# Four layer norms applied by ScalarE in place of VectorE, in a fused attention and FFN block

## The chip, the cores and the metric

The kernel runs on one core of one Trainium2 chip. The metric is device time in microseconds (us), the median of several executions. The engines are TensorE (PE, with its weight loads shown apart as PEld), VectorE (DVE), ScalarE (ACT), GpSimd (POOL) and SyncE (SP, which only issues DMAs here). Each engine runs its own instruction stream in order; streams wait for one another by semaphores.

## The reference

The input x is 8 sequences of 512 rows with 128 columns. With layernorm(v) = (v - mean) / sqrt(var + 1e-5) over the 128 columns, it computes

```
a = layernorm(x)
x = x + layernorm(attention(a) @ w_o)          # 16 heads of 64, masked softmax
h = layernorm(x)
x = x + layernorm(h @ W.T + b + h @ (up_aux @ lora_up @ lora_down @ down_aux).T)
```

The mask lets a row see its own segment of 64 rows and the rows at a distance of 4, 8, ... 256. So there are four layer norms for each sequence (called a batch here).

## The kernel before, in words

The work is cut into steps s. One step handles one pair of heads of one batch, so 8 steps make a batch and 64 make the whole; `Pos(i, s, lag)` says which pair an engine works on in a stage that lags by `lag` steps. All engines run `step` for the same s in the same order, each with its own part, and the stages of several pairs overlap:

- lag 5 (`LAG_Y`): TensorE projects the normed rows (`project`, L449 to L451) into the two PSUM banks `work0` and `work1`; ScalarE copies them to `y_sb` (L690, twice), makes a 16-bit `y_hi` (L694), and GpSimd the rest `y_lo` (L391).
- lag 6 (`LAG_S`): TensorE makes the scores (L472 the mask, then L455, L462). VectorE finds the row maxima (`turn`, `maxima`, `shifts`, L797 to L834), and a DMA writes them as a row into `y_lo`.
- lag 7: TensorE adds the shift to the scores; ScalarE takes the exponential (L710).
- lag 8: ScalarE makes the 16-bit `p_hi` (L699), GpSimd `p_lo` (L398).
- lag 9 (`LAG_PV`): TensorE multiplies with the normed rows (L499, L515) into `work0` and `work1`, ScalarE copies to `z_sb` (L705, twice), TensorE multiplies with `vo` (L524). VectorE divides and adds the even head to `att` (L778 to L789), ScalarE scales the odd one to `u_sb` (L720), GpSimd adds it (L404).

There are only two `work` banks. TensorE may write one again when the copy that reads it is done: project waits for `added` and `u_scaled`, the attention matmuls L499 wait for `y_copied`. The two score tiles alternate, so the first score matmul of a step (L472) waits for the exponential that ScalarE made in the step before.

A layer norm has three parts. VectorE takes the statistics (`norm_stats`, L759 and L763). GpSimd makes `rstd` as (var + eps) to the power -0.5 (`rsqrt`, L374 and L377). VectorE applies it, four instructions of 128 rows by 128 columns, each subtracting the mean and multiplying by rstd per row (L875 for the first norm, `norm_apply` L769 for the others). They stand at fixed steps. With the phase of a step as s modulo 8:

- `xn`, the first norm of the next batch: statistics at the end of phase 0, applied at the end of phase 2; transposed by TensorE (L554) in phase 4, where ScalarE and VectorE split it into 16-bit halves (L675, L676, L841, L843).
- `a_ln`: statistics at the end of phase 1, applied at the end of phase 2 behind xn; GpSimd adds the residual (`x_mid`, L421).
- `hid`: statistics of `x_mid` in phase 4, ahead of that step's maxima; applied at the end of phase 4; transposed (L560) in phase 6 for the FFN (L573), to which VectorE adds the bias (`ffn`, L854).
- `f_ln`: statistics at the end of phase 6, applied at the end of phase 7; GpSimd adds the residual (L432) and a DMA stores it.

The last three are the tail of a batch. The first tail begins in step 17, the last batch's tail runs after the last pair. Before step 5 there is a setup: weights are loaded, transposed and combined; the first batch's norm is in it, and the combined FFN weight and bias are copied by ScalarE (L740, L741) ahead of its first steps. Nothing but the order of the code and the semaphores orders the work.

Of the kernel before, what the change touches and what calls it, by code (L numbers as in the profile page):

```python
# [31 lines left out]
DIL = 4  # L32
# [6 lines left out]
P = 128  # L39
# [55 lines left out]
def dilated_attention_lora_block(nc, x, w_q, w_k, w_v, w_o, ffn_w, ffn_b, lora_down, lora_up, down_aux, up_aux, out):  # L95
# [14 lines left out]
    with ExitStack() as ctx:  # L110
# [52 lines left out]
        x_mv = sb("x_mv", [P, NP, 2])  # L163
        x_var = sb("x_var", [P, NP])
        x_rstd = sb("x_rstd", [P, NP])
        xn = sb("xn", [P, 8, D])
        xv_hi = [sb(f"xv_hi{i}", [P, 8, D], F16) for i in range(2)]
        xv_lo = [sb(f"xv_lo{i}", [P, 8, D], F16) for i in range(2)]
# [36 lines left out]
        t_mv = [sb(f"t_mv{i}", [P, DIL, 2]) for i in range(3)]  # L205
        t_var = [sb(f"t_var{i}", [P, DIL]) for i in range(3)]
        t_rstd = [sb(f"t_rstd{i}", [P, DIL]) for i in range(3)]


        w_loaded = sem("w_loaded")  # L210
# [9 lines left out]
        x_stats_ready = sem("x_stats_ready")  # L220
        x_var_ready = sem("x_var_ready")
        x_rstd_ready = sem("x_rstd_ready")
        xn_ready = sem("xn_ready")
        xn_class_ready = sem("xn_class_ready")
        xv_hi_ready = sem("xv_hi_ready")
# [39 lines left out]
        stats_ready = [sem(f"stats_ready{i}") for i in range(3)]  # L265
        var_ready = [sem(f"var_ready{i}") for i in range(3)]
        rstd_ready = [sem(f"rstd_ready{i}") for i in range(3)]
        a_ln_ready = sem("a_ln_ready")
        x_mid_ready = sem("x_mid_ready")
        hid_ready = sem("hid_ready")  # L270
# [74 lines left out]
        def _(pool):  # L345
# [21 lines left out]
            pool.affine_select(out=mask[:], in_=mask[:], compare_op=ALU.is_ge, fill=MASKED, base=SEG,  # L367
                               pattern=[[-1, P]], channel_multiplier=1).then_inc(const_ready, 1)

            def rsqrt(var, rstd, mv, ready, var_sem, rstd_sem, p):  # L370

                wait_batch(pool, ready, p, 1, 1)
                pool.sem_inc(pool_passed, 1)
                pool.tensor_scalar(var[:], mv[:, :, 1], 1.0, EPS, ALU.mult, ALU.add).then_inc(var_sem, 1)  # L374
                wait_batch(pool, var_sem, p, 1, 1)
                n = var.shape[1]
                pool.tensor_tensor(rstd[:], var[:], neg_half[:, 0:n], ALU.pow).then_inc(rstd_sem, 1)  # L377

            def step(i, s):
                p = Pos(i, s, LAG_TAIL)  # L380
                if p.g == GROUPS - 1 and p.valid(TOTAL):

                    wait_batch(pool, added, p, GROUPS, GROUPS)
                    wait_batch(pool, added_odd, p, GROUPS - 1, GROUPS - 1)
                    pool.tensor_tensor(att[p.par][:], att[p.par][:], att_odd[p.par][:], ALU.add).then_inc(att_ready, 1)
                p = Pos(i, s, LAG_Y)
                if p.valid(TOTAL):

                    wait_step(pool, y_hi_ready, p, 1, 1)
                    wait_step(pool, shifted, p, 1, -3)  # L390
                    pool.tensor_tensor(y_lo[p.s % 4][:].rearrange("d h p r x -> d (h p r x)"), y_sb[p.s % 2][:].rearrange("d h n -> d (h n)"),  # L391
                                       y_hi[p.s % 4][:].rearrange("d h p r x -> d (h p r x)"), ALU.subtract).then_inc(y_lo_ready, 1)
                p = Pos(i, s, LAG_SHIFT + 1)
                if p.valid(TOTAL):

                    wait_step(pool, p_hi_ready, p, 1, 1)
                    wait_step(pool, z_done, p, 1, -3)
                    pool.tensor_tensor(p_lo[p.s % 4][:], p32[p.s % 2][:], p_hi[p.s % 4][:], ALU.subtract).then_inc(p_ready, 1)  # L398
                p = Pos(i, s, LAG_PV)
                if p.g > 0 and p.valid(TOTAL):  # L400

                    wait_step(pool, u_scaled, p, 1, 1)
                    wait_batch(pool, added_odd, p, GROUPS - 1, p.g - 1)
                    pool.tensor_tensor(att_odd[p.par][:], att_odd[p.par][:], u_sb[p.s % 2][:], ALU.add).then_inc(added_odd, 1)  # L404
                p = Pos(i, s, 0)
                if p.g == G_STATS and p.valid(TOTAL):
                    rsqrt(x_var, x_rstd, x_mv, x_stats_ready, x_var_ready, x_rstd_ready, p)
                if p.g == G_XV and p.valid(TOTAL):

                    wait_batch(pool, z_done, p, GROUPS, -GROUPS)  # L410
                    wait_batch(pool, xv_hi_ready, p, 1, 1)
                    pool.tensor_tensor(xv_lo[p.par][:], xn[:], xv_hi[p.par][:], ALU.subtract).then_inc(xv_ready, 1)
                p = Pos(i, s, LAG_TAIL)
                if p.g == GROUPS - 1 and p.valid(TOTAL):
                    rsqrt(t_var[0], t_rstd[0], t_mv[0], stats_ready[0], var_ready[0], rstd_ready[0], p)
                p = Pos(i, s, LAG_TAIL + 1)
                if p.g == GROUPS - 1 and p.valid(TOTAL):

                    wait_batch(pool, a_ln_ready, p, 1, 1)
                    wait_batch(pool, res_loaded, p, 16, 16)  # L420
                    pool.tensor_tensor(x_mid[:], a_ln[:], x_res[:], ALU.add).then_inc(x_mid_ready, 1)  # L421
                p = Pos(i, s, LAG_TAIL + 2)
                if p.g == GROUPS - 1 and p.valid(TOTAL):
                    rsqrt(t_var[1], t_rstd[1], t_mv[1], stats_ready[1], var_ready[1], rstd_ready[1], p)
                p = Pos(i, s, LAG_TAIL + 5)
                if p.g == GROUPS - 1 and p.valid(TOTAL):
                    rsqrt(t_var[2], t_rstd[2], t_mv[2], stats_ready[2], var_ready[2], rstd_ready[2], p)
                p = Pos(i, s, LAG_TAIL + 6)
                if p.g == GROUPS - 1 and p.valid(TOTAL):

                    wait_batch(pool, f_ln_ready, p, 1, 1)
                    pool.tensor_tensor(x_out[:], f_ln[:], x_mid[:], ALU.add).then_inc(x_out_ready, 1)  # L432
# [232 lines left out]

        @block.scalar
        def _(act):
            def step(i, s):
                py, pm, ph, pv = (Pos(i, s, lag) for lag in (LAG_Y, LAG_SHIFT, LAG_SHIFT + 1, LAG_PV))
                p = Pos(i, s, 0)  # L670
# [40 lines left out]
                if pv.valid(TOTAL):  # L711

                    u = work[1][:].rearrange("q (r d) -> q r d", r=DIL)
                    to = att_odd[pv.par] if pv.g == 0 else u_sb[pv.s % 2]
                    wait_step(act, rden_ready, pv, HG, HG)
                    if pv.g > 0:

                        wait_batch(act, added_odd, pv, GROUPS - 1, max(pv.g - 2, 0))
                    for r in range(DIL):
                        last = act.activation(to[:, r, :], u[:, r, :], ACT.Copy, scale=rden[1][:, r:r + 1])  # L720
                    last.then_inc(u_scaled, 1)


            act.dma_start(w_sb[:], ffn_w).then_inc(f_loaded, 16)
# [30 lines left out]
        def _(dve):  # L755
            def norm_stats(tiles, src, stats, mv, step_sem, ready, p):

                for t in range(tiles):
                    dve.bn_stats(stats[:, t, :], src[:, t, :]).then_inc(step_sem, 1)  # L759
                wait_batch(dve, step_sem, p, tiles, tiles)  # L760
                dve.sem_inc(dve_passed, 1)
                for t in range(tiles):
                    last = dve.bn_aggr(mv[:, t, :], stats[:, t, :])  # L763
                last.then_inc(ready, 1)

            def norm_apply(to, src, n, ready, p):
                wait_batch(dve, rstd_ready[n], p, 1, 1)
                for r in range(DIL):
                    last = dve.tensor_scalar(to[:, r, :], src[:, r, :], t_mv[n][:, r, 0:1], t_rstd[n][:, r:r + 1], ALU.subtract, ALU.mult)  # L769
                last.then_inc(ready, 1)  # L770

            def add_even(p):
# [63 lines left out]
            def step(i, s):  # L836
# [26 lines left out]
                if p.g == G_STATS and p.valid(TOTAL):  # L863
# [2 lines left out]
                    wait_batch(dve, x_var_ready, p, 1, 0)  # L866
                    wait_batch(dve, xn_ready, p, 1, 0)
                    norm_stats(NP, x_in[p.par], x_stats, x_mv, x_stat_step, x_stats_ready, p)
                if p.g == G_NORM and p.valid(TOTAL):

                    wait_batch(dve, x_rstd_ready, p, 1, 1)
                    wait_batch(dve, xv_ready, p, 1, 0)
                    wait_batch(dve, xT_done, p, 1, 0)
                    for t in range(NP):
                        last = dve.tensor_scalar(xn[:, DIL + t, 1:D], x_in[p.par][:, t, 1:D], x_mv[:, t, 0:1], x_rstd[:, t:t + 1],  # L875
                                                 ALU.subtract, ALU.mult)
                    last.then_inc(xn_ready, 1)
                if p.g == G_XV and p.valid(TOTAL):

                    wait_batch(dve, xn_class_ready, p, 16 * NP, 16 * NP)  # L880
# [3 lines left out]
                if tail[0]:  # L884
# [2 lines left out]
                    dve.memset(att[pt[0].par][:, :, 0:1], 0.0).then_inc(added_zero, 1)  # L887
                    wait_batch(dve, added_zero, pt[0], 1, 1)
                    norm_stats(DIL, att[pt[0].par], t_stats[0], t_mv[0], stat_step[0], stats_ready[0], pt[0])
                if tail[1]:  # L890
                    norm_apply(a_ln, att[pt[1].par], 0, a_ln_ready, pt[1])
                if tail[3]:
                    norm_apply(hid, x_mid, 1, hid_ready, pt[3])
                if tail[5]:
                    wait_batch(dve, ffn_ready, pt[5], 1, 1)
                    norm_stats(DIL, ffn, t_stats[2], t_mv[2], stat_step[2], stats_ready[2], pt[5])
                if tail[6]:
                    norm_apply(f_ln, ffn, 2, f_ln_ready, pt[6])

            first_steps(step)  # L900

# [60 lines left out]
```

## Time and profile before

| | |
|---|---|
| median of 3 runs | 696.86 us (696.86 to 697.78) |
| the profiled execution | 697.42 us, its span 695.7 us |
| mean granted TensorE clock | 0.954 |
| busy share of the span | PE 89%, PEld 65%, DVE 82%, ACT 69%, POOL 72% |
| table loads on ScalarE | 1 |

Busy shares are means over the whole span. In the rows below, a line of the timeline begins with the start and the duration of a merged run of equal instructions, with their count behind the x; the idle time just before it and what ended that idle time stand in square brackets. Idle time of an engine that is not the bottleneck costs nothing. Times count from the span's start.

### The profile page before, as it was taken

To read this page: it belongs to the slowest core of one execution; us is meant where nothing else is said; L and a number is where in the kernel's file an instruction comes from. 1 tells how busy PE (TensorE), PEld (TensorE's weight loads), DVE (VectorE), ACT (ScalarE), POOL (GpSimd) and SP (SyncE) were. 2 spreads that over 40 slices of the span, in tenths; PEclk is the share of its full clock that TensorE was granted. 3 is DMA by queue.
4 is the path that set the end of the run, shared out by engine and by line. 5 is a ranking of instruction groups with operands and counts; after the bars stand their busy time and mean duration, and the time that the engine had idled before them with its cause. 6 is when DMAs were issued, how large, how long until landed. Compare 5 with 4: busy or idle time off the path is not lost.

```text
span 695.7 us, 21519 instructions
## 1 busy us (share of the span) xinstructions
PE 616.3 (89%) x8677; PEld 452.3 (65%) x8677; DVE 567.8 (82%) x1531; ACT 477.2 (69%) x740; POOL 503.2 (72%) x297
## 2 busy tenths in 40 slices
PE   3775999999999989998999999998999899997731
PEld 1743667777677767776777767776777677776631
DVE  1537797799989998999989998999899998899343
ACT  1044678887778877887788787887788678886520
POOL 2023677888788787887888878878788788886352
PEclk9759999999999999999999999999999999999785
DMA  5000000001001000100001100100010000000000
GB/s 159 1 0 17 2 17 3 2 18 32 3 2 33 24 11 3 32 18 17 2 2 34 32 4 2 33 21 14 2 33 18 17 3 2 18 17 3 2 31 15
DMA packets 14199, 12.14 MB, mean 17 GB/s; under 512 B 2223, under 2 KB 11668, under 8 KB 14100
## 3 DMA queue, kind: packets, MB, share of 16 engines
q1 hardware_dynamic: 13632, 10.62, 5.0%
q8 instruction: 68, 1.11, 0.7%
q14 instruction: 31, 0.25, 0.1%
q10 hardware_dynamic: 468, 0.15, 0.1%
HBM read 6.44 MB, written 2.10 MB: 12 GB/s over the span
## 4 chain that ended last, share of the span: by engine, by line
PE 51%; DVE 29%; issue 8%; ACT 8%; POOL 2%; DMA 1%; ACTq 0%; POOLq 0%; DVEq 0%
PE work L524 11%; PE score L455 7%; DVE blk_max L802 6%; DVE turned L797 6%; PE work L499 6%; PE score L462 5%; PE work L449 4%; PE work L515 4%; PE score L472 3%; PE work L451 3%; PE work L450 3%; DVE quad_max L810 2%; ACT p_hi L699 2%; DVE att L789 2%; PE work L573 2%
## 5 line engine op out<-in xcount | busy, mean ns | idle before, releaser
L398 POOL TENSOR_TENSOR p_lo<-p,p_hi 128x1536 f16<-128x1536 f32 x64 | 198.8, 3106 | 0.9 <-ACT p_hi L699 0.9
L391 POOL TENSOR_TENSOR y_lo<-y_sb,y_hi 128x1024 f16<-128x1024 f32 x64 | 136.6, 2135 | 60.8 <-ACT y_hi L694 60.7
L690 ACT ACTIVATE y_sb<-work 128x512 f32<-128x512 f32 x128 | 76.4, 597 | 91.6 <-PE work L451 88.3
L797 DVE STREAM_TRANSPOSE turned<-score 128x1536 f32<-128x1536 f32 x64 | 113.3, 1770 | 27.4 <-PE score L462 27.4
L524 PE MATMUL work<-vo,z_sb 128*128 128x128 f32 x1024 | 131.3, 281 | 3.5 <-ACT z_sb L705 3.5
L524 PEld LDWEIGHTS work<-vo,z_sb 128*128 128x128 f32 x1024 | 119.1, 191 | 10.6 <-ACT z_sb L705 5.6
L802 DVE TENSOR_REDUCE blk_max<-turned 128x48 f32<-128x1536 f32 x64 | 112.2, 1753 | 2.2
L404 POOL TENSOR_TENSOR att_odd<-att_odd,u_sb 128x512 f32<-128x512 f32 x56 | 81.6, 1457 | 29.8 <-ACT u_sb L720 29.7
L710 ACT ACTIVATE p<-score,g_max 128x1536 f32<-128x1536 f32 x64 | 98.6, 1541 | 2.5 <-PE score L462 2.4
L720 ACT ACTIVATE u_sb<-work,rden 128x128 f32<-128x128 f32 x224 | 63.8, 368 | 49.7 <-DVE rden L785 49.7
L699 ACT ACTIVATE p_hi<-p 128x1536 f16<-128x1536 f32 x64 | 94.0, 1468 | 0.0
L705 ACT ACTIVATE z_sb<-work 128x512 f32<-128x512 f32 x128 | 68.5, 583 | 10.7 <-PE work L499 6.4
L694 ACT ACTIVATE y_hi<-y_sb 128x1024 f16<-128x1024 f32 x64 | 67.6, 1057 | 2.0
L789 DVE SCALAR_TENSOR_TENSOR att<-work,rden,att 128x128 f32<-128x128 f32 x224 | 66.6, 339 | 2.0
L449 PE MATMUL work<-xC_hi,g_hi 128*128 128x512 f16 x128 | 50.8, 397 | 8.2 <-DVE xC_lo L843 5.7
L810 DVE TENSOR_REDUCE quad_max<-blk_max 32x48 f32<-32x48 f32 x256 | 49.1, 192 | 8.1
L499 PE MATMUL work<-p_hi,xv_hi 128*128 128x128 f16 x512 | 51.1, 223 | 3.4 <-POOL p_lo L398 1.9
L450 PE MATMUL work<-xC_hi,g_lo 128*128 128x512 f16 x128 | 50.0, 391 | 0.0
L451 PE MATMUL work<-xC_lo,g_hi 128*128 128x512 f16 x128 | 50.0, 391 | 0.0
L499 PE MATMUL work<-p_lo,xv_hi 128*128 128x128 f16 x512 | 50.0, 220 | 0.0
L499 PE MATMUL work<-p_hi,xv_lo 128*128 128x128 f16 x512 | 50.0, 220 | 0.0
L472 PE MATMUL score<-mask,ident_b 128*128 128x512 bf16 x128 | 39.6, 392 | 8.3 <-ACT p L710 5.0
(138 smaller groups left out, 1111.4 us busy)
## 6 DMA issues: line engine op xcount, KB each, us to landing
x_in<-_attn_hidden_states_dram SPq DMA_DIRECT2D x8, 256.0 KB, 3.0
xn<-xn SPq DMA_DIRECT2D x32, 64.0 KB, 2.3
x_res<-_attn_hidden_states_dram SPq DMA_DIRECT2D x8, 256.0 KB, 2.6
out_dram<-x_out SPq DMA_DIRECT2D x8, 256.0 KB, 2.1
y_lo<-shift SPq DMA_DIRECT2D x64, 2.0 KB
wq_sb<-in_L_attn_w_q_dram SPq DMA_DIRECT2D x1, 512.0 KB, 4.8
wk_sb<-in_L_attn_w_k_dram SPq DMA_DIRECT2D x1, 512.0 KB, 5.8
wv_sb<-in_L_attn_w_v_dram SPq DMA_DIRECT2D x1, 512.0 KB, 7.2
```

What stands on the lines that cost most here:

```text
L391: pool.tensor_tensor(y_lo[p.s % 4][:].rearrange("d h p r x -> d (h p r x)"), y_sb[p.s % 2][:].rearrange("d h n -> d (h n)"), y_hi[p.s % 4] ...
L398: pool.tensor_tensor(p_lo[p.s % 4][:], p32[p.s % 2][:], p_hi[p.s % 4][:], ALU.subtract).then_inc(p_ready, 1)
L404: pool.tensor_tensor(att_odd[p.par][:], att_odd[p.par][:], u_sb[p.s % 2][:], ALU.add).then_inc(added_odd, 1)
L449: pe.matmul(work[h][:], g_hi[:, head, :], xh, start=True, stop=False)
L499: last = pe.matmul(z[h][:, r, :], xv[p.par][:, r, :], pr[p.s % 4][:, col:col + P], start=h == first and n == 0 and r == 0, stop=h != first ...
L524: last = pe.matmul(work[h][:, r * P:(r + 1) * P], z_sb[p.s % 2][h][:, r * P:(r + 1) * P], vo[:, h * PAIRS_W + p.g, :], start=True, stop=True)
L690: act.activation(y_sb[py.s % 2][:, h, :], work[h][:], ACT.Copy).then_inc(y_copied, 1)
L699: act.activation(p_hi[ph.s % 4][:], p32[ph.s % 2][:], ACT.Copy).then_inc(p_hi_ready, 1)
L710: act.activation(p32[pm.s % 2][:], score[pm.s % 2][:], ACT.Exp, scale=exp_scale).then_inc(exp_ready, 1)
L789: last = dve.scalar_tensor_tensor(att[p.par][:, r, :], u[:, r, :], rden[0][:, r:r + 1], att[p.par][:, r, :], ALU.mult, ALU.add)
L797: dve.transpose(turned[:], score[p.s % 2][:]).then_inc(turned_ready, 1)
L802: dve.tensor_reduce(blk_max[:], turned[:].rearrange("q (b k) -> q b k", k=32), AX_X, ALU.max).then_inc(blk_max_ready, 1)
```

## The change

ScalarE applies all four norms. It has an instruction that computes function(scale * in + bias), and with the function Identity, scale = rstd and bias = -mean * rstd it gives the norm; scale and bias are read per row from memory. The new tiles `x_off` and `t_off` hold -mean * rstd. GpSimd makes them in `rsqrt`, two instructions of 4 columns behind the power, with a wait between. VectorE's four places are taken out. On ScalarE the norms stand at the end of the same steps, behind u_sb; they wait for `off_ready` in place of `rstd_ready`. Statistics, residual sums and all other work stay where they were.

```diff
@@ rsqrt on GpSimd
                 pool.tensor_tensor(rstd[:], var[:], neg_half[:, 0:n], ALU.pow).then_inc(rstd_sem, 1)
+                pool.tensor_scalar(off[:], mv[:, :, 0], -1.0, None, ALU.mult).then_inc(off_sem, 1)
+                wait_batch(pool, rstd_sem, p, 1, 1)
+                wait_batch(pool, off_sem, p, 2, 1)
+                pool.tensor_tensor(off[:], off[:], rstd[:], ALU.mult).then_inc(off_sem, 1)
...
@@ ScalarE
+            def norm_apply(to, src, n, ready, p):
+
+                wait_batch(act, off_ready[n], p, 2, 2)
+                for r in range(DIL):
+                    last = act.activation(to[:, r, :], src[:, r, :], ACT.Identity, bias=t_off[n][:, r:r + 1], scale=t_rstd[n][:, r:r + 1])
+                last.then_inc(ready, 1)
...
                     last.then_inc(u_scaled, 1)
+                if p.g == G_NORM and p.valid(TOTAL):
+
+                    wait_batch(act, x_off_ready, p, 2, 2)
+                    wait_batch(act, xv_ready, p, 1, 0)
+                    wait_batch(act, xT_done, p, 1, 0)
+                    for t in range(NP):
+                        last = act.activation(xn[:, DIL + t, 1:D], x_in[p.par][:, t, 1:D], ACT.Identity, bias=x_off[:, t:t + 1], scale=x_rstd[:, t:t + 1])
+                    last.then_inc(xn_ready, 1)
+                pn = Pos(i, s, LAG_TAIL + 1)
+                if pn.g == GROUPS - 1 and pn.valid(TOTAL):
+                    norm_apply(a_ln, att[pn.par], 0, a_ln_ready, pn)
+                pn = Pos(i, s, LAG_TAIL + 3)
+                if pn.g == GROUPS - 1 and pn.valid(TOTAL):
+                    norm_apply(hid, x_mid, 1, hid_ready, pn)
+                pn = Pos(i, s, LAG_TAIL + 6)
+                if pn.g == GROUPS - 1 and pn.valid(TOTAL):
+                    norm_apply(f_ln, ffn, 2, f_ln_ready, pn)
...
@@ VectorE
-            def norm_apply(to, src, n, ready, p):
-                wait_batch(dve, rstd_ready[n], p, 1, 1)
-                for r in range(DIL):
-                    last = dve.tensor_scalar(to[:, r, :], src[:, r, :], t_mv[n][:, r, 0:1], t_rstd[n][:, r:r + 1], ALU.subtract, ALU.mult)
-                last.then_inc(ready, 1)
...
-                if p.g == G_NORM and p.valid(TOTAL):
-
-                    wait_batch(dve, x_rstd_ready, p, 1, 1)
-                    wait_batch(dve, xv_ready, p, 1, 0)
-                    wait_batch(dve, xT_done, p, 1, 0)
-                    for t in range(NP):
-                        last = dve.tensor_scalar(xn[:, DIL + t, 1:D], x_in[p.par][:, t, 1:D], x_mv[:, t, 0:1], x_rstd[:, t:t + 1],
-                                                 ALU.subtract, ALU.mult)
-                    last.then_inc(xn_ready, 1)
...
-                if tail[1]:
-                    norm_apply(a_ln, att[pt[1].par], 0, a_ln_ready, pt[1])
-                if tail[3]:
-                    norm_apply(hid, x_mid, 1, hid_ready, pt[3])
...
-                if tail[6]:
-                    norm_apply(f_ln, ffn, 2, f_ln_ready, pt[6])
```

## Rows read from the trace of the kernel before

**Rows 1.** Busy time, share of the span and instructions of each engine.

```profile
PE 616.3 (89%) x8677; PEld 452.3 (65%) x8677; DVE 567.8 (82%) x1531; ACT 477.2 (69%) x740; POOL 503.2 (72%) x297
```

**Rows 2.** Chain that ended last, share of the span by engine.

```profile
PE 51%; DVE 29%; issue 8%; ACT 8%; POOL 2%; DMA 1%; ACTq 0%; POOLq 0%; DVEq 0%
```

**Rows 3.** By stretch: length, busy per engine, clock, DMA; phases 4 (untailed), 3, 4, 5.

```profile
98.66:109.16 10.50, 9.33 (x138) 6.85 (x137) 8.21 (x20) 8.14 (x13) 6.58 (x4) 1.00 0.01 2
463.85:472.77 8.92, 8.92 (x134) 6.40 (x133) 8.78 (x21) 7.15 (x11) 6.95 (x5) 1.00 0.09 24
472.77:484.41 11.64, 9.47 (x138) 6.84 (x137) 10.36 (x33) 8.14 (x13) 9.01 (x6) 1.00 0.03 7
484.41:493.19 8.78, 8.78 (x134) 6.48 (x133) 8.51 (x22) 7.17 (x11) 6.74 (x4) 1.00 0.01 3
```

**Rows 4.** Timeline of ScalarE, phase 3, then phase 5.

```profile
464.60 1.14 ACT L720 ACTIVATE u_sb<-work,rden 128x128 f32<-128x128 f32 x4 [0.81 <-DVE rden L785]
...
467.26 0.60 ACT L690 ACTIVATE y_sb<-work 128x512 f32<-128x512 f32 x1 [0.94 <-PE work L451]
...
484.90 1.14 ACT L720 ACTIVATE u_sb<-work,rden 128x128 f32<-128x128 f32 x4 [0.54 <-DVE rden L785]
...
487.67 0.60 ACT L690 ACTIVATE y_sb<-work 128x512 f32<-128x512 f32 x1 [0.94 <-PE work L451]
...
491.60 1.54 ACT L710 ACTIVATE p<-score,g_max 128x1536 f32<-128x1536 f32 x1
```

**Rows 5.** Groups by line and shape, ScalarE: count | busy, mean ns | idle before.

```profile
L690 ACT ACTIVATE y_sb<-work 128x512 f32<-128x512 f32 x128 | 76.4, 597 | 91.6 <-PE work L451 88.3
L694 ACT ACTIVATE y_hi<-y_sb 128x1024 f16<-128x1024 f32 x64 | 67.6, 1057 | 2.0
L720 ACT ACTIVATE u_sb<-work,rden 128x128 f32<-128x128 f32 x224 | 63.8, 368 | 49.7 <-DVE rden L785 49.7
L740 ACT ACTIVATE weffT<-score 128x128 f32<-128x128 f32 x1 | 0.3, 277 | 2.3 <-PE score L630 2.3
```

**Rows 6.** Timeline of VectorE, the shift of phase 1, then phase 2's end.

```profile
456.72 0.96 DVE L834 TENSOR_TENSOR shift<-neg_maxT 8x128 f16<-8x128 f32 x1
...
467.96 1.10 DVE L769 TENSOR_SCALAR a_ln<-att,t_mv,t_rstd 128x128 f32<-128x128 f32 x4
```

**Rows 7.** Timeline of TensorE, phase 4.

```profile
474.80 0.66 PE L554 MATMUL work<-ident,xn 128*128 128x128 f32 x4 [0.99 <-DVE att L789]
```

**Rows 8.** Timeline of GpSimd, first instruction of a norm's power.

```profile
459.33 0.19 POOL L374 TENSOR_SCALAR t_var<-t_mv 128x4 f32<-128x4 f32 x1 [1.79 <-DVE t_mv L763]
459.61 1.02 POOL L377 TENSOR_TENSOR t_rstd<-t_var,neg_half 128x4 f32<-128x4 f32 x1
```

**Rows 9.** Timeline of all engines in the setup.

```profile
15.61 1.11 PE L554 MATMUL work<-ident,xn 128*128 128x128 f32 x4
...
15.89 0.27 ACT L741 ACTIVATE bias<-score 128x128 f32<-128x128 f32 x1
...
19.32 0.45 PE L638 MATMUL score<-ident,wq_sb 128*128 128x128 f32 x1 [2.59 <-DVE xC_lo L843]
```

**Rows 10.** Timeline of the end, steps 68 to 72 and the last tail.

```profile
635.56 3.70 DVE L769 TENSOR_SCALAR hid<-x_mid,t_mv,t_rstd 128x128 f32<-128x128 f32 x3
...
638.25 2.05 PE L524 MATMUL work<-vo,z_sb 128*128 128x128 f32 x16
...
645.01 1.11 PE L560 MATMUL work<-ident,hid 128*128 128x128 f32 x4 [4.71 <-DVE att L789]
...
664.69 0.40 PE L499 MATMUL work<-p_hi,xv_hi 128*128 128x128 f16 x4 [1.90 <-POOL p_lo L398]
...
676.65 1.12 DVE L769 TENSOR_SCALAR a_ln<-att,t_mv,t_rstd 128x128 f32<-128x128 f32 x4 [1.53 <-POOL t_rstd L377]
```

**Rows 11.** By stretch, as Rows 3, of the end.

```profile
645.00:655.30 10.30, 8.75 (x97) 7.00 (x97) 1.82 (x6) 3.94 (x8) 4.45 (x2) 0.52 0.01 2
664.70:669.00 4.30, 4.23 (x87) 3.87 (x88) 2.25 (x7) 1.19 (x2) 2.43 (x2) 1.00 0.09 31
```

More of the change, by code:

```diff
@@ L165, in dilated_attention_lora_block @@
         x_rstd = sb("x_rstd", [P, NP])
+        x_off = sb("x_off", [P, NP])
         xn = sb("xn", [P, 8, D])
@@ L207, in dilated_attention_lora_block @@
         t_rstd = [sb(f"t_rstd{i}", [P, DIL]) for i in range(3)]
+        t_off = [sb(f"t_off{i}", [P, DIL]) for i in range(3)]
         w_loaded = sem("w_loaded")
@@ L222, in dilated_attention_lora_block @@
         x_rstd_ready = sem("x_rstd_ready")
+        x_off_ready = sem("x_off_ready")
         xn_ready = sem("xn_ready")
@@ L267, in dilated_attention_lora_block @@
         rstd_ready = [sem(f"rstd_ready{i}") for i in range(3)]
+        off_ready = [sem(f"off_ready{i}") for i in range(3)]
         a_ln_ready = sem("a_ln_ready")
@@ L368, in _, with rsqrt @@
                                pattern=[[-1, P]], channel_multiplier=1).then_inc(const_ready, 1)
-            def rsqrt(var, rstd, mv, ready, var_sem, rstd_sem, p):
+            def rsqrt(var, rstd, off, mv, ready, var_sem, rstd_sem, off_sem, p):
                 wait_batch(pool, ready, p, 1, 1)
@@ L406, in step @@
                 if p.g == G_STATS and p.valid(TOTAL):
-                    rsqrt(x_var, x_rstd, x_mv, x_stats_ready, x_var_ready, x_rstd_ready, p)
+                    rsqrt(x_var, x_rstd, x_off, x_mv, x_stats_ready, x_var_ready, x_rstd_ready, x_off_ready, p)
                 if p.g == G_XV and p.valid(TOTAL):
@@ L414, in step @@
                 if p.g == GROUPS - 1 and p.valid(TOTAL):
-                    rsqrt(t_var[0], t_rstd[0], t_mv[0], stats_ready[0], var_ready[0], rstd_ready[0], p)
+                    rsqrt(t_var[0], t_rstd[0], t_off[0], t_mv[0], stats_ready[0], var_ready[0], rstd_ready[0], off_ready[0], p)
                 p = Pos(i, s, LAG_TAIL + 1)
@@ L423, in step @@
                 if p.g == GROUPS - 1 and p.valid(TOTAL):
-                    rsqrt(t_var[1], t_rstd[1], t_mv[1], stats_ready[1], var_ready[1], rstd_ready[1], p)
+                    rsqrt(t_var[1], t_rstd[1], t_off[1], t_mv[1], stats_ready[1], var_ready[1], rstd_ready[1], off_ready[1], p)
                 p = Pos(i, s, LAG_TAIL + 5)
                 if p.g == GROUPS - 1 and p.valid(TOTAL):
-                    rsqrt(t_var[2], t_rstd[2], t_mv[2], stats_ready[2], var_ready[2], rstd_ready[2], p)
+                    rsqrt(t_var[2], t_rstd[2], t_off[2], t_mv[2], stats_ready[2], var_ready[2], rstd_ready[2], off_ready[2], p)
                 p = Pos(i, s, LAG_TAIL + 6)
```

## The prediction, made before the result was known

> **What bounds the kernel now.** I read the busy table first [rows 1]: TensorE is busy 89% of the span and VectorE 82%, ScalarE and GpSimd some 70%. That favours taking work from VectorE, but it is a mean. The chain of waits that ended last [rows 2] names two owners, TensorE with 51% and VectorE with 29%, so some stretches belong to one and some to the other. The busy time by step tells which [rows 3]; I cut it at the starts of TensorE's steps (the first of the two mask matmuls, L472). A step takes 8.78 us where TensorE has no gap. Two phases of the eight (step number modulo 8) go over that. Phase 4 takes 11.64 us, with TensorE busy for 9.47 and VectorE for 10.36. The same phase in the second batch, when no tail ran beside it, took 10.50. So VectorE's tail work costs phase 4 about 1.15 us, and this is what a lighter VectorE can win in a period. Phase 6 carries TensorE's own extra work, the transposes of hid and the FFN matmuls. The rest, phase 3 with 8.92 among them, stand on TensorE's 8.8.
>
> Then ScalarE's order of time [rows 4]. From the second y_sb copy (487.67 in phase 5) to the end of the exponential (491.60 + 1.54 = 493.14) it runs without a gap, and TensorE's next step, whose first matmul needs the exponential of the step before it, starts at 493.19. Here lies the point: this half of ScalarE's step is as tight as TensorE's. ScalarE is only 69% busy, but its free time is ahead of that second y_sb copy, and whatever overruns that room delays the next TensorE step one for one. The norms are put exactly into that room, behind u_sb.
>
> **What one group of four costs on ScalarE.** No row shows an ACTIVATE with two pointer operands. u_sb (one pointer, from PSUM, 128 columns) takes 368 ns; the plain copy of the same size takes 277 [rows 5], so a pointer costs 91. Four u_sb take 1.14 us together [rows 4], which puts their starts 0.257 us apart, an overlap of 0.11. SBUF as the source: y_hi takes 1057 ns for 1024 columns where PSUM copies, drawn through 277 at 128 and 597 at 512 columns, would take 1024, so 0.03 more [rows 5]. Together 368 + 91 + 20 to 30, about 0.48 us, with starts 0.37 apart: four push back what follows by 1.48 us and end 3 x 0.37 + 0.48 = 1.59 after their start. Bounds: 1.03 if second pointer and SBUF are free (0.257 apart), 1.92 if nothing overlaps (0.48 apart). I take 1.48, since each part has its own row. The Trainium skill (ScalarE: Activation LUTs, section What ACT_TABLE_LOAD costs) gives 93 ns for each pointer and an overlap of 93 ns between neighbours; the trace agrees on the first pointer, and no run here shows the second. By its figures the estimate is 1.54 us a group, and the sum below would be some 2 us higher.
>
> **The room.** In phase 5 u_sb ends at 486.04, the norm could start 0.11 earlier, the first y_sb copy needs 0.49 of ScalarE, and the second starts at 487.67: room 1.25 us [rows 4]. A single group therefore overruns by 0.23. That holds in phase 5 (hid, issued at the end of phase 4) and in phase 0 (f_ln, issued at the end of phase 7), whose rows repeat these. At the end of phase 2 ScalarE gets two groups, xn and a_ln. u_sb ends at 465.74 and the second y_sb copy stood at 467.26 [rows 4]: room 1.14, need 2.96, overrun 1.82. TensorE shows it as a wait ahead of L499, which needs the first y_sb copy to free its bank, and again at the next step's start.
>
> **What VectorE gives back.** In phase 2 xn and a_ln end at 469, where the next turned transpose follows at once [rows 6]; without them it starts when the scores are there. In phase 4 TensorE's transposes of xn wait 0.99 us for att on VectorE [rows 7]. The transpose is now early, and with step 3 itself 1.8 longer the wait goes. Late next is the round trip transposes, ScalarE's xC_hi, VectorE's xC_lo, which the tail-free step of 10.50 contains [rows 3]: gain 1.15. x_mid's statistics (1.3 us) stay on VectorE behind it, inside the slack that the vanished hid leaves.
>
> **GpSimd** gets two 4-column products after each power. The scaling by -1 costs what t_var does, 0.19 [rows 8]; the product of two tensors is bounded by that and by the power's 1.02; I take 0.2, with a 0.09 wait between: 0.48 us a norm. Most of it lands ahead of a y_lo that waits for y_hi anyway. Not in phase 0: there the power, the att sum, y_lo and p_lo run in a row, and VectorE's shift of phase 1 already took 0.96 us [rows 6], for 8 rows of 128. That lateness reaches u_sb of phase 2, where there is no room. Part of the 0.48 is taken back because VectorE, rid of f_ln, delivers x_mv earlier; I charge 0.2 a period, with ends 0 and 0.48.
>
> **Sum.** A period is 1.82 + 0.2 (phase 3) + 0.23 + 0.23 - 1.15 (phase 4) = +1.33 us; six full periods, steps 17 to 64, +8.0. Steps 10 (xn alone) and 66 (a_ln alone): +0.5. Start: today the transposes of xn begin at 15.61, long after xn; now ScalarE reaches xn only behind the bias copy that ends at 16.16, and the weights wait for xC_lo [rows 9]. 16.05 + 1.59 gives 17.64, so +2.1. End, three norms of the last batch with nothing beside them: a_ln took VectorE 1.12 us and waited for rstd [rows 10]; ScalarE 1.59 and GpSimd 0.48 more make 0.95 each, +2.9. Step 71: 664.69 waited for a p_lo that stands behind the power [rows 10]: +0.5. One large gain: at step 68 hid on VectorE dragged on to 639.2, three instructions taking 3.70 us, and TensorE then waited 4.71 us until 645.01 [rows 10]. Without it L560 comes as soon as att allows. The output matmuls before it end at 638.25 + 2.05 = 640.30, u_sb follows such an end by 0.49 (484.41 and 484.90), and the last att ends a little behind that start, about 640.9: -4.1. The 10.3 us that followed the wait ran at the lower clock level, 0.52 granted, 1.2 GHz, with TensorE busy 8.75 [rows 11]; at 2.4 GHz that work would be 4.4 shorter. The 1.90 pause before 664.69 was followed by the full level [rows 11], but the new pauses fall in a thinly filled stretch, so I take half, -2.2, ends 0 and -4.4.
> +8.0 + 0.5 + 2.1 + 2.9 + 0.5 - 4.1 - 2.2 = +7.7 us. The profiled execution took 697.42 us (span 695.7 and 1.7 around it), giving 705.1; the median of the runs is 0.56 lower, so the forecast is **704.5 us**, 1.1% slower.
>
> **Rivals.**
> - *Cheap pointers (not slower).* With the 0.257 spacing of u_sb a single group (1.03) fits the room, the double overruns by 0.92, and a period costs 0.92 + 0.2 - 1.15, about 0. Start +1.6, end norms 3 x 0.50, step 71 +0.5, steps 68 to 70 -6.3: -2.7, 694.2 us. It decides where the spacing is under 0.30. For it: u_sb's overlap; against: the 91 ns step between 277 and 368.
> - *ScalarE's lateness is swallowed.* If the tight run of rows 4 had slack that I don't see, only gains remain in the steps: 6 x -1.15, -6.3, and the same edges +5.5: -7.7, 689.2. The Trainium skill (Perfetto Trace Analysis, section Optimizing Scalar/DVE Operations) says that where DVE is saturated, moving work to Scalar may pay, and would have it so. Against it: 493.14 and 493.19.
> - *No overlap*, 1.92 a group: 2.70 + 0.2 + 2 x 0.67 - 1.15 = 3.09 a period, 18.5, and 1.3 + 2.4 + 3.8 + 0.5 - 6.3: +20.2, 717.1.
> - *The product costs as much as the power*: 0.8 more in each period, each end norm and step 71: 8.0 higher, 712.5.
> - *The new 1.8 us wait of phase 3 drops the clock*, 4.4 us each time as at 645: +26, 731. Against it: the 1.90 pause.
>
> **How the numbers follow.** Forecast 0.65, cheap pointers 0.08, swallowed 0.07, no overlap 0.07, dear product 0.08, clock 0.05. Its own range: 0.1 us on a group moves 30 groups' worth, 3 us; the clock 2.2; GpSimd 1.5: 700 to 709. 694 to 714 leaves out the swallowed case, the clock and no overlap, 0.19. A measurement here tells about 0.2% (1.4 us) from no change. Faster: 0.07 swallowed and most of the cheap case, 0.12; same: its rest and the forecast's low edge, 0.07; slower 0.81.
>
> **What would show it.** Right: norm groups on ScalarE with starts 0.37 us apart; phase 3 near 10.9 us with a wait of TensorE ahead of L499 put down to y_sb; phase 4 near 10.5; phases 5 and 0 near 9.0; the transposes of xn at 17.6 in the start; no 4.7 us wait before L560. Wrong: phases 3, 5 and 0 unchanged (ScalarE had slack), or spacing far from 0.37, or a lower granted clock inside the periods, or phase 4 still at 11.6 (then att was not what held it).

## The result, and the profile after

The changed kernel takes **710.29 us** (median of 5 runs, 709.4 to 710.92) beside 697.14 for the kernel before on the same chip (5 runs, 696.86 to 699.09): a ratio of 1.0186, interval 1.0165 to 1.0207. It is slower by 1.9% where 1.1% was forecast; 710.29 lies above the prediction's 700 to 709 for the forecast alone and inside its wider 694 to 714. Its profiled execution took 710.92 us with a span of 709.1.

The busy table and the first line of the chain of the changed kernel:

```profile
PE 618.1 (87%) x8677; PEld 455.9 (64%) x8677; DVE 519.6 (73%) x1403; ACT 523.0 (74%) x868; POOL 514.3 (73%) x361
...
PE 45%; DVE 24%; ACT 17%; issue 9%; POOL 2%; DMA 1%; ACTq 0%; POOLq 0%; DVEq 0%
```

Beside [rows 1, 2]: VectorE's busy time fell by 48 us and ScalarE's rose by 46, so the change does what it says. But in the chain VectorE fell by 5 points only, and ScalarE rose from 8% to 17%.

VectorE's busy time also held time in which it did no work. Two groups of the kernel before (count, then busy time, mean ns of one), then xn and a sum on GpSimd in its timeline:

```profile
L769 DVE TENSOR_SCALAR hid<-x_mid,t_mv,t_rstd 128x128 f32<-128x128 f32 x32 | 18.9, 646 | 1.5 <-POOL t_rstd L377 1.5
L769 DVE TENSOR_SCALAR a_ln<-att,t_mv,t_rstd 128x128 f32<-128x128 f32 x32 | 9.9, 368 | 1.5 <-POOL t_rstd L377 1.5
...
465.82 1.36 POOL L404 TENSOR_TENSOR att_odd<-att_odd,u_sb 128x512 f32<-128x512 f32 x1
465.98 2.06 DVE L875 TENSOR_SCALAR xn<-x_in,x_mv,x_rstd 128x127 f32<-128x127 f32 x4
```

The same instruction takes 0.33 us undisturbed. In steps 17 to 64 the first of each xn, hid and f_ln group took 1.29 to 1.38 us and ended 0.08 us behind the sum that GpSimd was making (att_odd); a_ln had no such neighbour. Of the 61 us that the four norms kept VectorE busy, some 26 were of this kind (estimate: 32 groups at the 1.10 us of an undisturbed one make 35).

The table by stretch, columns as in [rows 3], cut at TensorE's steps: phase 3 of the first period, of two later ones, then phases 4 and 5, and last the stretch behind the wait in the last period's phase 3.

```profile
163.45:174.71 11.26, 8.99 (x135) 6.41 (x133) 7.96 (x21) 9.99 (x19) 9.23 (x5) 1.00 0.09 25
475.43:488.12 12.69, 10.43 (x135) 7.49 (x134) 7.92 (x21) 10.21 (x19) 10.66 (x5) 0.87 0.08 23
553.65:566.33 12.68, 10.41 (x134) 7.44 (x133) 7.92 (x21) 10.21 (x19) 10.65 (x5) 0.87 0.08 22
488.12:498.50 10.38, 9.24 (x139) 6.87 (x137) 9.22 (x28) 8.14 (x13) 6.08 (x7) 1.00 0.01 3
498.50:507.53 9.03, 8.83 (x134) 6.50 (x133) 7.15 (x18) 8.46 (x15) 7.11 (x4) 1.00 0.01 2
559.65:564.40 4.75, 4.75 (x84) 3.72 (x84) 2.52 (x5) 3.67 (x5) 3.97 (x3) 0.64 0.12 34
```

Phase 4 gave back what was forecast (10.38, was 11.64), phase 5 overruns as forecast (9.03, was 8.78). Phase 3 shows two lengths. In the first period it is 11.26 at full clock. In the other five it is 12.64 to 13.00, and the granted clock is 0.87 over the step, 0.64 in the 4.75 us behind TensorE's wait.

ScalarE's timeline of that last phase 3, then TensorE's around its wait, then the same place in the first period:

```profile
554.83 1.14 ACT L735 ACTIVATE u_sb<-work,rden 128x128 f32<-128x128 f32 x4 [1.25 <-DVE rden L811]
555.85 1.64 ACT L743 ACTIVATE xn<-x_in,x_off,x_rstd 128x127 f32<-128x127 f32 x4
557.38 1.65 ACT L680 ACTIVATE a_ln<-att,t_off,t_rstd 128x128 f32<-128x128 f32 x4
558.92 1.07 ACT L705 ACTIVATE y_sb<-work 128x512 f32<-128x512 f32 x2
...
559.65 0.38 PE L507 MATMUL work<-p_hi,xv_hi 128*128 128x128 f16 x4 [1.86 <-ACT y_sb L705]
560.87 1.03 PE L463 MATMUL score<-y_lo,xC_hi 128*128 128x256 f16 x4
...
169.45 0.38 PE L507 MATMUL work<-p_hi,xv_hi 128*128 128x128 f16 x4 [1.86 <-ACT y_sb L705]
170.67 0.61 PE L463 MATMUL score<-y_lo,xC_hi 128*128 128x256 f16 x4
```

The two groups stand behind u_sb, y_sb behind them, and TensorE waits 1.86 us for its bank. TensorE's wait is the same in both periods; then the same four score matmuls take 1.03 us in one and 0.61 in the other. That is the clock, and it makes 12.65 of 11.26: 1.39 us a time.

Where the 13.4 us of span came from, with the step starts of both traces: up to step 6 +1.5, steps 17 to 64 +15.6, from step 69 to the end -3.8; the rest +0.2.

### The profile page after: what moved, and what is told of

Its sections match the earlier page's. It is cut to its first block, busy times and chain, and to the rows that moved or that the text cites. A ratio compares the mean times of both kernels' runs of the same rounds, so it can differ in the third digit from the quotient of the medians.

```text
span 709.1 us, 21615 instructions
## 1 busy us (share of the span) xinstructions
PE 618.1 (87%) x8677; PEld 455.9 (64%) x8677; DVE 519.6 (73%) x1403; ACT 523.0 (74%) x868; POOL 514.3 (73%) x361
## 4 chain that ended last, share of the span: by engine, by line
PE 45%; DVE 24%; ACT 17%; issue 9%; POOL 2%; DMA 1%; ACTq 0%; POOLq 0%; DVEq 0%
PE work L532 10%; PE work L507 7%; PE score L463 6%; DVE blk_max L828 5%; DVE turned L823 5%; PE score L470 4%; PE work L523 4%; ACT u_sb L735 4%; PE work L457 3%; ACT y_sb L705 3%; DVE att L815 2%; PE score L480 2%; ACT p_hi L714 2%; PE work L459 2%; PE work L458 2%
## 5 line engine op out<-in xcount | busy, mean ns | idle before, releaser
L705 ACT ACTIVATE y_sb<-work 128x512 f32<-128x512 f32 x128 | 74.1, 597 | 72.6 <-PE work L459 70.0
L412 POOL TENSOR_TENSOR att_odd<-att_odd,u_sb 128x512 f32<-128x512 f32 x56 | 79.9, 1427 | 25.1 <-ACT u_sb L735 25.0
L457 PE MATMUL work<-xC_hi,g_hi 128*128 128x512 f16 x128 | 50.8, 397 | 10.3 <-DVE xC_lo L869 5.4
L507 PEld LDWEIGHTS work<-p_hi,xv_hi 128*128 128x128 f16 x512 | 30.4, 98 | 30.5 <-issue 19.3
```

Source lines behind the costliest of these rows:

```text
L507: last = pe.matmul(z[h][:, r, :], xv[p.par][:, r, :], pr[p.s % 4][:, col:col + P], start=h == first and n == 0 and r == 0, stop=h != first ...
L705: act.activation(y_sb[py.s % 2][:, h, :], work[h][:], ACT.Copy).then_inc(y_copied, 1)
```

## The experiments

"Phase 3" stands below for the length of TensorE's step in that phase, as in [rows 3]; kernel before 8.93, changed kernel 11.26 or 12.65.

**relief: only what VectorE gives up.** The kernel before without the instructions that apply the four norms; the normed tiles hold constants, so this part of the computation is left out.

```diff
             def norm_apply(to, src, n, ready, p):
-                for r in range(DIL):
-                    last = dve.tensor_scalar(...)
-                last.then_inc(ready, 1)
+                dve.sem_inc(ready, 1)
```

> The kernel before, with VectorE's sixteen norm instructions a batch left out and nothing put in their place (the four norm tiles hold a constant). It prices what a lighter VectorE alone is worth. My theory: phase 4 falls from 11.64 to about 10.4, phases 1, 3 and 6 by 0.1 to 0.15 each, all others stay at 8.78, so some -1.6 us a period and -10 over six; TensorE's wait of 4.71 us ahead of L560 and the clock after it go (-7.6); the last batch's three norms themselves (-3.4). About 676 us. Rival (phase 4 is held by something else than VectorE): phase 4 stays at 11.6 and the time is near 686.

Measured 675.22, ratio 0.9675 (0.9638 to 0.9713). Phase 3 is 8.82, phase 4 10.35, phase 6 10.73, all others 8.78. In its profiled execution steps 17 to 64 are 9.7 us shorter and the part from step 69 on 11.0, both as expected. So VectorE's load was worth some 21 us; what ScalarE and GpSimd charge for taking it over is the rest of the way to 710.

**act_extra: only what ScalarE takes on.** The kernel before, and at the four places on ScalarE four ACTIVATEs from a constant tile into a scratch tile, with two pointers (the xn of the setup left out).

```diff
+                def dummy(k):
+                    for r in range(DIL):
+                        act.activation(junk[:, k, r, :], vo[:, r, :], ACT.Identity, bias=neg_half[:, 0:1], scale=neg_half[:, 1:2])
```

> The kernel before, VectorE's norms kept, and at the four places ScalarE also runs the same instructions (two pointer operands, 128 columns, SBUF to SBUF) from a constant tile into a scratch tile; no engine waits for them. It prices ScalarE's half alone. My theory (no slack behind ScalarE's room): phases 5 and 0 go from 8.78 to about 9.03, phase 3 from 8.92 to about 12.3 with a granted clock under 1 in it, and phase 4 falls to about 10.4 although VectorE is not relieved, since the longer phase 3 lets it catch up; +2.5 us a period, about 712 us. Rival (ScalarE's lateness is swallowed): 697. Rival (the loss comes from GpSimd's products or the new waits): 697 to 699.

Measured 701.97, ratio 1.0076 (1.0048 to 1.0104). The steps went as the theory has it and the end didn't. Phases 0 and 5 are 9.04. By stretch, phase 3 of two periods:

```profile
313.82:324.55 10.73, 8.86 (x135) 6.42 (x133) 9.93 (x27) 9.99 (x19) 8.24 (x5) 1.00 0.10 26
468.00:480.13 12.13, 10.27 (x134) 7.45 (x133) 9.90 (x27) 10.31 (x19) 9.65 (x5) 0.86 0.08 23
```

All six have the 1.86 us wait; four run at the lower clock and two don't, 1.4 us apart. Phase 4 is 10.35 here too, though VectorE has kept its norms: the longer step before it gives VectorE its time back. So the 1.15 of the prediction comes with relief or with a late step, and the two don't add. At the end, hid of step 68 took 2.15 us and TensorE's wait for the transposes was 1.82, where [rows 10] has 4.71. Most of the 4.71 was no price of VectorE's norm but of its meeting a p_lo on GpSimd: in the kernel before p_lo ran from 635.52 to 638.67, and one of hid's four instructions took 3.19 us beside it, from 635.56 to 638.75. The four instructions of that hid (shortest, median and longest in ns):

```profile
L769 DVE TENSOR_SCALAR hid<-x_mid,t_mv,t_rstd x4: 327/856/3190, 634.2 to 638.9; 128x128 f32<-128x128 f32 x4
```

Here shifted timing alone takes 2.9 of the 4.71 away, with VectorE's norms all in place; in relief, without them, the wait is 0.61. In the profiled execution (698.34 us) the part from step 69 on is 6.4 us shorter than before, and the two periods without the lower clock save 2.8: together the larger part of what it lacks to the expected 712.

**pool_extra: only GpSimd's two products.** The kernel before with them behind each power, read by nobody.

> The kernel before, and GpSimd also makes the two products of 4 columns for each norm; nobody reads them. It prices GpSimd's part alone. My theory: 0.5 us a norm; VectorE's shift of phase 1 grows from 0.96 to about 1.4 us, u_sb of phase 2 and phase 4 come 0.45 later; +0.45 a period and 2 at the end, about 702 us. Rival (dear product): over 706. Rival (all hidden): 697 to 698.

Measured 705.76, ratio 1.0115 (1.0084 to 1.0146): 1.39 us a period, three times what the theory said. Phase 3 is 9.33, phase 4 12.16, phase 6 11.16. On VectorE the shift of phase 1 takes 1.51 (0.96 in [rows 6]). In this setting the products are dear, though they take 0.5 us a norm. The shift of phase 2 is longer too, 0.72 for 0.28, and behind the two VectorE comes into phase 4 some 0.5 us later than in the kernel before, which is what phase 4 grew by; the last three experiments say why a shift is long. Phase 6 grew by 0.3, as did the shift of phase 4 (0.57 for 0.28); that link is not shown.

**xn_phase1: the two groups apart.** The changed kernel with xn one step earlier.

```diff
-                if p.g == G_NORM and p.valid(TOTAL):
+                if p.g == G_NORM - 1 and p.valid(TOTAL):
```

> The changed kernel with xn one step earlier on ScalarE (end of phase 1), so that no step has two groups. My theory: phase 3 falls from 12.65 to about 9.7 (one group, with u_sb 0.44 later than before), no dip of the granted clock in it, phase 2 rises by 0.25 to 9.05, phase 4 stays at 10.4; about -2.7 us a period, 695 to 696 us. Rival (what costs phase 3 is the wait for a_ln, x_mid or GpSimd, not the sum of two groups): phase 3 stays over 11 us and the time over 706.

Measured 693.88, ratio 0.9956 (0.9932 to 0.998). Phase 3 is 9.50 and phase 2 9.04, with the clock at 1.00 throughout. One word of code turns the loss of 1.9% into a gain of 0.4%: two groups of 1.54 us in one room of 1.25 was the fault.

**room: is the room 1.25 us?** The changed kernel with one of hid's instructions ahead of u_sb and three behind, and f_ln with a fifth.

> The changed kernel with two places altered, to measure the room itself. hid: one of its four instructions goes ahead of u_sb, where ScalarE waits 0.54 us for rden, three stay behind u_sb (3 x 0.385 = 1.16 us, under the room of 1.25). f_ln: a fifth, unused instruction behind the four. My theory (overrun = spacing times count, less 1.25, one for one): phase 5 falls from 9.03 to 8.78, phase 0 rises from 9.04 to 9.43; phase 3 stays. Rival (a fixed cost of the new wait or of GpSimd's products makes the 0.25): phase 5 stays at 9.03 and phase 0 moves by less than 0.2. The total says little, about 711 us.

One run, 711.12. Phase 5 fell to 8.78 and phase 0 rose from 9.04 to 9.43: 0.39 for one instruction. Three instructions, 1.16 us, fit the room and cost nothing; of the fourth 0.26 sticks out, and the fifth costs its whole 0.39.

**split2 and split1: where the clock starts to fall.** The changed kernel with two, and with one, of xn's instructions ahead of u_sb, where ScalarE waits anyway.

```diff
+                    for t in (0, 1):          # split1: (0,)
+                        last = act.activation(xn[:, DIL + t, 1:D], ...)
...
-                    for t in range(NP):
+                    for t in (2, 3):          # split1: (1, 2, 3)
```

> The changed kernel with two of xn's four instructions ahead of u_sb of phase 2, in the 1.25 us for which ScalarE waits for rden there; six stay behind it. It shortens TensorE's wait of phase 3 from 1.86 to about 1.1 us. If the dip of the granted clock needs the long wait, phase 3 falls from 12.65 to about 10.5 in all periods and the time to 698 or 699; if the dip comes with the shorter wait as well, phase 3 stays near 11.9 and the time near 706. If GpSimd's part set phase 3, nothing moves.

> The changed kernel with one of xn's four instructions moved ahead of u_sb, where ScalarE idles 1.25 us in phase 3; TensorE's wait ahead of L507 falls from 1.86 to about 1.5 us. With two ahead (split2) every period's phase 3 took 10.50 at a granted clock of 1.00; with none, five of six took 12.65 at a lower clock. Theory that the clock falls after a wait of some length (between the 1.1 of split2 and the 1.86 of the change): either phase 3 near 10.9 in all periods without a dip (the length decides above 1.5), or near 12.25 with a dip in most (it decides below 1.5). Rival, that the length of the wait isn't what decides: a mixture, some periods 10.9 and some 12.25. Whole time 702 without dips, 709 with them.

Measured 699.56 for split2, ratio 1.0042 (1.002 to 1.0064), and 701.37 in the one run of split1. TensorE's wait is 1.09 and 1.48 us, phase 3 10.50 and 10.87 in nearly all periods, and none of the twelve has a lower clock. Split1's first and last phase 3, by stretch:

```profile
163.37:174.25 10.88, 8.98 (x134) 6.41 (x133) 7.97 (x21) 9.90 (x19) 9.24 (x5) 1.00 0.09 26
545.95:556.82 10.87, 8.99 (x134) 6.41 (x133) 7.96 (x21) 9.91 (x19) 9.23 (x5) 1.00 0.09 26
```

One instruction of 0.385 us moved is worth 1.78 in each such period, 0.39 of it itself and 1.39 the clock. But the length of the wait alone doesn't decide. With waits of 1.86 us in phase 3 the clock fell in 14 of 18 places (changed kernel 5 of 6, room 5, act_extra 4). In off_dve, told below, waits of 1.79 to 1.90 us ahead of another matmul (L453) were followed by the lower level in 1 of 17 places, waits of 2.71 to 2.73 us there in 5 of 6. Two of its places, the first instruction behind each wait and then the 4.75 us from there:

```profile
169.46 0.39 PE L453 MATMUL work<-xC_hi,g_hi 128*128 128x512 f16 x1 [1.80 <-DVE att L834]
169.46:174.21 4.75, 4.75 (x90) 3.05 (x90) 3.09 (x7) 4.72 (x11) 3.20 (x3) 1.00 0.16 44
...
241.36 0.39 PE L453 MATMUL work<-xC_hi,g_hi 128*128 128x512 f16 x1 [2.72 <-DVE att L832]
241.36:246.11 4.75, 4.75 (x38) 2.71 (x38) 3.31 (x15) 3.97 (x10) 1.21 (x2) 0.64 0.21 56
```

Near the end, the 2.44 us wait at 674.82 of the changed kernel was followed by the full level (674 to 679 us: 1.00), as was the 1.90 of [rows 11]; but waits of 2.44 to 2.45 at the same place of the other kernels were followed by the lower level in five of eight. What tells these places apart stays open.

**spread, ahead3, off_dve, early_x: a version that pays.** Spread puts xn at the end of phase 1 and, of every group, one instruction ahead of u_sb and three behind; the first xn and the last batch's three norms stay on VectorE as in the kernel before. Ahead3 is spread with three of a_ln's ahead. Off_dve is spread with -mean * rstd made by one VectorE instruction in place of GpSimd's products. Early_x is ahead3 with x's statistics and power moved from the end of phase 0 to the end of phase 4 of the period before, and its load earlier still.

```diff
@@ off_dve, VectorE behind the maxima
+                        dve.scalar_tensor_tensor(off[:], mv[:, :, 0], -1.0, rstd[:], ALU.mult, ALU.mult).then_inc(off_sem, 2)
@@ early_x, VectorE and GpSimd
-                p = Pos(i, s, 0)
+                p = x_pos(i, s, 4)
                 if p.g == G_STATS and p.valid(TOTAL):
```

> What the runs so far point to: xn at phase 1, and of every group one instruction ahead of u_sb and three behind it, so that nothing overruns but phase 3 (where u_sb comes late); the first batch's xn and the last batch's three norms stay on VectorE, as in the kernel before. My theory: phases 0, 2 and 5 at 8.78, phase 3 near 9.1, phase 4 at 10.35, phase 6 at 10.73, about 74.1 us a period against 75.46 before; the setup as before; the end some 6 us shorter than before. About 682 us. Rival (ScalarE's tightness lies elsewhere): phases 0, 2 and 5 stay at 9.04 and the time at 689 or over.

> The version spread (685.11) with three of a_ln's four instructions ahead of u_sb in phase 2 in place of one. There u_sb waits 1.25 us for rden, which is time for three instructions of 0.385. If what holds phase 3 at 9.36 is ScalarE's overrun behind u_sb, two instructions less behind it bring it to about 8.8 to 8.95: six periods by 0.4 to 0.55, 682 to 683 us. Rival, that the lateness of VectorE's rden alone holds it: phase 3 stays at 9.3 to 9.4 and the time at 685.

> The version spread (685.11) with -mean * rstd made by VectorE, one instruction of 128x4 behind the maxima, in place of GpSimd's two products. If GpSimd's two products are what delays VectorE's shift of phase 1 (1.40 us where it took 0.96 before) and thereby u_sb of phase 2, the shift goes back to 0.9 to 1.0 and phase 3 falls from 9.36 to about 9.0: 682.5 to 683.5 us. Rival, that an instruction on VectorE, some 0.1 to 0.2 us with its wait for rstd, costs as much as it saves: 685 or more, with phase 3 at 9.3 or above.

> The version ahead3 (684.42) with x's statistics on VectorE and x's power and products on GpSimd at the end of phase 4 of the period before, in place of the end of phase 0 (the load of x two steps earlier still; the first two batches stay as they were). In ahead3 the shift of phase 1 on VectorE takes 1.40 us and ends 0.14 us behind a p_lo on GpSimd that started late because x's power, its products and the att sum stand ahead of it; in quiet phases the shift takes 0.28. Theory: VectorE's shift is held until GpSimd's p_lo ends, and this is what makes att late for TensorE (0.40 us wait in phase 3). Then the shift falls to about 0.3, phase 3 from 9.35 to 8.8 to 8.95, six periods 2.4 to 3.3 us, 681 to 682 us, if phases 4 to 6 keep their 10.35, 8.78 and 10.73. Rival: the shift's 1.40 comes from its own wait and phase 3 stays at 9.35, or the 1.7 us of GpSimd work now delay y_lo and p_lo of phase 5 and the shift there, and what phase 3 gains is lost in phases 5 and 6: 684 us or more.

| | median us | ratio to before (interval) | phase 3 |
|---|---|---|---|
| spread | 685.11 | 0.9846 (0.9806 to 0.9887) | 9.36 |
| ahead3 | 684.42 | 0.9822 (0.9786 to 0.9858) | 9.35 |
| off_dve | 747.79 | 1.0734 (1.0683 to 1.0786) | 10.2 to 10.8 |
| early_x | 680.81 | 0.9798 (0.9769 to 0.9828) | 8.78 |

Spread brought phases 0, 2 and 5 to about 8.8 as expected, and phase 3 only to 9.36. Ahead3's rival held: with ScalarE no longer late, phase 3 stayed. TensorE there waits for VectorE's att, which is late. Ahead3, GpSimd, VectorE and TensorE:

```profile
522.86 3.10 POOL L408 TENSOR_TENSOR p_lo<-p,p_hi 128x1536 f16<-128x1536 f32 x1
...
524.70 1.40 DVE L885 TENSOR_TENSOR shift<-neg_maxT 8x128 f16<-8x128 f32 x1
...
533.29 0.39 PE L459 MATMUL work<-xC_hi,g_hi 128*128 128x512 f16 x1 [0.40 <-DVE att L840]
```

The shift has 8 rows of 128 and takes 0.28 us in a quiet phase. Here it is issued inside p_lo and ends 0.14 us behind it. Off_dve failed for the same reason, and shows it most plainly. Its VectorE instruction has four columns. First its group of instructions (count, then busy time, mean ns of one, idle before), then rows of the timeline, first in the setup and then in a full step:

```profile
L909 DVE SCALAR_TENSOR_TENSOR t_off<-t_mv,t_rstd 128x4 f32<-128x4 f32 x21 | 46.2, 2201 | 3.1 <-POOL t_rstd L381 2.5
```

```profile
7.15 0.16 DVE L909 SCALAR_TENSOR_TENSOR x_off<-x_mv,x_rstd 128x4 f32<-128x4 f32 x1 [1.63 <-POOL x_rstd L381]
...
216.41 3.10 POOL L402 TENSOR_TENSOR p_lo<-p,p_hi 128x1536 f16<-128x1536 f32 x1
...
217.39 2.13 DVE L909 SCALAR_TENSOR_TENSOR t_off<-t_mv,t_rstd 128x4 f32<-128x4 f32 x1
```

Four columns take 0.16 us with nothing beside them on GpSimd and 2.20 us in the mean of the tail's norms: 217.39 + 2.13 is 219.52, and p_lo ends at 219.51. In all 28 places beside a p_lo the two ends lie within 0.03 us of each other. VectorE stands until GpSimd's instruction is over, then rden, att and TensorE are late by it: 62.7 us over spread, of which the six falls of the clock told above make some 8 (estimate, 1.39 each). The Trainium skill (SBUF — State Buffer, section SBUF: two separate sides) says that a VectorE instruction with two SBUF inputs and a GpSimd instruction that reads SBUF exclude each other for the whole instruction; these rows agree, 2.13 us for four columns.

Early_x takes away the cause. With x's power gone from ahead of it, p_lo of phase 1 runs from 520.39 to 523.50, and the shift comes after it (timeline of GpSimd and VectorE, then the table by stretch for phase 3):

```profile
520.39 3.11 POOL L418 TENSOR_TENSOR p_lo<-p,p_hi 128x1536 f16<-128x1536 f32 x1
...
523.71 0.28 DVE L896 TENSOR_TENSOR shift<-neg_maxT 8x128 f16<-8x128 f32 x1
```

```profile
530.84:539.62 8.78, 8.78 (x134) 6.48 (x133) 6.88 (x18) 8.42 (x15) 8.09 (x5) 1.00 0.12 32
```

Phase 3 is now without a gap on TensorE, and phases 4 and 6 kept their 10.36 and 10.74. This is the fastest version that computes everything, 2.0% under the kernel before. What the earlier power would give the kernel before, with its norms on VectorE, was not run.

## Why the prediction was right, and where it wasn't

The direction and the main mechanism held: ScalarE's room behind u_sb was what the change ran out of. The size was short by 5.8 us, and the step that failed is the clock, which the sum put at nothing inside the periods. It alone is 7.0 us; start and end came out 1.5 lower than forecast and hide part of it.

- **One group on ScalarE.** Forecast 1.48 us, starts 0.37 apart, 1.59 to its end. Measured 1.64 to 1.65 to the end and 0.385 apart: 1.54. So the group was 0.06 dearer than forecast. The higher estimate of 1.54 that stood beside it, by the Trainium skill's figures (ScalarE: Activation LUTs, section What ACT_TABLE_LOAD costs), was the better one.
- **Phases 0 and 5.** Forecast +0.23 each, measured +0.26 and +0.25 (8.78 to 9.04 and 9.03). The room experiment confirms the 1.25.
- **Phase 4.** Forecast -1.15, measured -1.27. Right in size; act_extra shows that the late step 3 alone would have given it.
- **Phase 3 at full clock.** Forecast +1.82 and 0.2 for GpSimd, measured +2.33. The larger part of the difference is GpSimd's: u_sb waits 1.25 us for rden where [rows 4] has 0.81, so 0.44 in place of 0.2; two groups at 0.06 make 0.12 more. The shift of phase 1 takes 1.40, in [rows 6] 0.96. The prediction saw the place and took this for a lateness that is partly made good; off_dve and early_x show a blocked instruction.
- **The period.** At full clock the steps add up to 0.26 - 0.09 + 0.02 + 2.33 - 1.27 + 0.25 - 0.14 = +1.36, forecast +1.33. That these agree so closely is luck: phase 3 came 0.31 over its forecast, and phases 1, 4 and 6 together 0.35 under theirs.
- **The clock, the step that failed.** It stood among the rivals at 0.05 with 4.4 us each time, argued away with one pause of 1.90 us at the end [rows 11]. It came in five of six periods at 1.39, and a lower granted clock inside the periods was one of the prediction's own signs of being wrong. That is 7 us of the +15.6 of steps 17 to 64, where +8.0 was forecast. Both the chance and the price were off. One pause was too little to go by: at the same place a 2.44 us wait of the later kernels was followed by either level. The price was taken from 10.3 us at the lower level where these dips last under 5.
- **The start.** Forecast +2.1 (though 17.64 - 15.61 is 2.03), measured +1.5 at step 6. The transposes of xn came 1.85 us behind the bias copy (forecast 1.75 by 17.64 - 15.89), but the setup of this run was 0.6 earlier up to there (bias copy at 15.31).
- **The end.** Forecast -2.9 in all (-4.1, -2.2, +2.9, +0.5), measured -3.8. The 4.71 us wait before the transposes of hid is 0.61, 4.1 less as forecast. The clock stayed at 1.00 behind it, and the stretch up to the p_lo wait of step 71 got some 3.5 shorter by it, where half of 4.4 was taken. The p_lo wait is 2.44, 0.54 longer, as forecast, and what follows it, with the last batch's norms, grew by 3.3 where 2.9 was forecast. But the cause of the 4.71 was mis-told: for the larger part it was not VectorE's load as such, but hid and p_lo side by side, as act_extra shows.
- **Steps 10 and 66.** Forecast +0.5, measured +0.15: steps 11 and 67 grew by 0.25 each, and step 12 and those around step 66 gave most of it back.

The rivals: cheap pointers needed starts under 0.30 apart, and they are 0.385; no overlap would have 0.48. Swallowed lateness is out by room, where one instruction more costs 0.39. The dear product is out as an instruction (0.23 and 0.20 us); as a delay of VectorE it has a counterpart in the kernel before: pool_extra found 1.39 us a period, where this rival's 0.8 and the forecast's 0.2 make 1.0.

## What to carry to other kernels

An engine's free time is worth only what stands idle at the place where the work is put. Take the gap behind the last thing that the work may follow, count whole instructions into it, and spread a group over several gaps, on both sides of a wait that is there anyway: the same four norms cost 1.9% behind u_sb and gave 1.8% spread over the gaps (ahead3, where the first xn and the last batch's three norms stayed on VectorE); moving x's power out of the way as well made it 2.0%. When an instruction of a few columns takes microseconds on VectorE, look at what GpSimd ran at that time, and try first to move that work: here this took the last gap out of phase 3 (early_x), while moving the products onto VectorE cost 62.7 us (off_dve).

## What the runs showed of the hardware

- A VectorE instruction with two SBUF inputs ended with the GpSimd instruction that was running: 0.28 us became up to 1.92 for the shift (pool_extra; 1.40 in most periods of the changed kernel), and four columns took 2.20 in place of 0.16. So did the norms on VectorE, with one tensor and two per-row pointers in SBUF: 0.33 us became 1.29 to 1.38 beside the sum of att_odd and 3.19 beside p_lo. The blocked time counts as busy in the profile. The att instructions, with one input in PSUM, kept their 0.32 us beside a p_lo (532.91 in ahead3). The kernel before had it already: its shift of [rows 6] ends at 457.68, p_lo on GpSimd at 457.55.
- TensorE's granted clock fell after 14 of 18 waits of 1.86 us in phase 3, after none of 12 of 1.48 or 1.09 there, after 1 of 17 of 1.79 to 1.90 ahead of another matmul (off_dve), and after five of nine of 2.44 to 2.45 near the end. A dip in phase 3 cost 1.39 us.
- Two pointers on an ACTIVATE of 128 columns from SBUF: 0.50 us for one, starts 0.385 apart.
